# Splitting the normalized rows before they are stored, transposing them by DMA, and reordering the attention iterations and the opening

## What was changed

- The third norm's rows are scaled, split into a float16 high and low half by ScalarE and GpSimd (`xn3_h`), and stored side by side, 2 x 256 float16 per token in place of 256 float32: the same bytes.
- A slot's gathered rows are transposed by a DMA on SyncE's queue (`transpose_rows`), straight to the layout that the matmuls read. TensorE's transposes, ScalarE's rounding and VectorE's remainder of each slot are gone.
- The gate's operand is transposed by a DMA as well (`transpose_normed`), and the gate becomes 12 float16 products per sequence in place of 4 float32 ones. It stands early in SyncE's iteration and waits for the split rows.
- The order of the work in the attention iterations and in `first_fronts` is changed on all five queues. TensorE waits for the gate's weights later in the opening.

```diff
@@ -99,7 +99,7 @@
 
 
         entries = nc.dram_tensor("entries", [ENTRIES, 2], F32, kind="Internal").ap()
-        normed = nc.dram_tensor("normed", [B * S + SLOT, D], F32, kind="Internal").ap()
+        normed = nc.dram_tensor("normed", [B * S + SLOT, 2 * D], F16, kind="Internal").ap()
 
         gu_split = nc.dram_tensor("gu_split", [E, P, 2, NC * 2 * F], F16, kind="Internal").ap()
         down_split = nc.dram_tensor("down_split", [E, P, 2, FC * D], F16, kind="Internal").ap()
@@ -118,6 +118,7 @@
         mask_h = sb("mask_h", [B, S], F16)
         mask_bias = sb("mask_bias", [P, NT, B])
         wg_sb = sb("wg_sb", [P, NC, E])
+        wg_split = sb("wg_split", [P, 2, NC, E], F16)
         WQK, WK, WV1, WQ, WV2, WFC = range(6)
         HI, LO = 0, 1
...
@@ -266,8 +267,9 @@
         o_t = ab("o_t", [P, 2, HJ // 2, S])
         o_n = ab("o_n", [P, NT, D])
         o_nt = ab("o_nt", [P, NC, S])
-        xn3 = ab("xn3", [P, 2, NT, D])
-        xn3_t = ab("xn3_t", [P, NC, S])
+        xn3 = o_n
+        xn3_h = ab("xn3_h", [P, 2, NT, 2 * D], F16)
+        xn3_t = ab("xn3_t", [P, NT, 2 * NC, P], F16)
 
 
         attention.close()
...
+            def transpose_normed(c, p):
+
+                sp.wait_ge(xn3_lo, c + 2)
+                sp.sem_inc(sp_passed, 1)
+                sp.wait_ge(gate_ps, c + 1)
+                sp.sem_inc(sp_passed, 1)
+                sp.dma_start_transpose(xn3_t[:].rearrange("p t a n -> p (t a) n"),
+                                       xn3_h[:, p].rearrange("p t d -> p (t d)")).then_inc(xn3t_in, 16)
...
@@ -525,6 +534,9 @@
             def iteration(b, p, h, c, t, s, f, n):
                 if n:
                     load_pieces(b + 3, h + 1 + p, 1 - p)
+                if c:
+                    store_stream(b - 1)
+                    transpose_normed(b - 1, 1 - p)
                 if f and (not isinstance(b, int) or b + 4 < B):
                     load_next(b + 4, p)
                 if f:
@@ -539,26 +551,25 @@
                     stack_q_lo(b + 2, p)
                 if c:
                     store_normed(b - 1, 1 - p)
-                    store_stream(b - 1)
...
+            def transpose_rows(j, g):
+                sp.wait_ge(rows_in[j], 16 * g + 16)
+                sp.sem_inc(sp_passed, 1)
+                sp.dma_start_transpose(rows_t[:, j], rows[:, j]).then_inc(rows_t_in[j], 16)
...
+            def slot(s, j, g, weights, ahead):
 
                 if weights:
                     e, new = expert(s + STREAMS), other(s + STREAMS)
                     sp.wait_ge(gu_ps, FP * s + FP)
+                    transpose_rows(j, g + 1)
                     load_gate_up(e, j, new)
                     sp.wait_ge(down_ps, s + 1)
                     load_down(e, j, new)
@@ -647,7 +670,11 @@
                         entries_at(s + 2 * STREAMS, j)
...
                 rest(o_nt, o_nh, ont_sb, ont_lo, c)
 
+            def xn3_rest(c, p):
+                pool.wait_ge(xn3_hi, c + 1)
+                nc.gpsimd.tensor_tensor(xn3_h[:, p, :, D:2 * D], xn3[:], xn3_h[:, p, :, 0:D], ALU.subtract
+                                        ).then_inc(xn3_lo, 1)
+
             def split_lo(k, i):
                 pool.wait_ge(piece_hi, CHUNKS * k + i + 1)
                 pool.sem_inc(pool_passed, 1)
...
 
             def t_gate(c):
                 act.wait_ge(logits_sb, c + 1)
-                nc.scalar.activation(gexp[:], logits[:], ACT.Exp).then_inc(gexp_sb, 1)
+                nc.scalar.activation(gexp[:], logits[:], ACT.Exp, scale=1 / (RSCALE * PSCALE)).then_inc(gexp_sb, 1)
 
             def split_hi(k, i, p, u):
 
...
@@ -1239,8 +1283,6 @@
                                          scale=1 / (WSCALE * RSCALE)).then_inc(silu_sb, 1)
                     if f >= 1:
                         act_round(s, f - 1)
-                    if f == 1 and ahead:
-                        rows_round(s + 1, 1 - j % 2)
                     if f == 2 and j % 2 == 1:
                         result(s - 1, j - 1)
...
@@ -1869,11 +1918,6 @@
                     nc.vector.tensor_tensor(half_tab[:, 2, :, 0], half_last[:, :, 0], slot_ec[:, FULL - STREAMS:FULL],
                                             ALU.not_equal).then_inc(table_sb, 1)
 
-            def rows_rest(s, p):
-                vec.wait_ge(rhi_sb, s + 1)
-                nc.vector.scalar_tensor_tensor(rows_lo[:, p], rows_bank[:, 0:D].rearrange("p (c n) -> p c n", c=NC),
-                                               RSCALE, rows_hi[:, p], ALU.mult, ALU.subtract).then_inc(rlo_sb, 1)
-
             def act_rest(s, f):
                 vec.wait_ge(ahi_sb, FP * s + f + 1)
...
@@ -2198,16 +2238,13 @@
                 project(tail, o_nh, WFC, 0, OF_LO, stop=True)
                 project(tail, o_nh, WFC, 1, OF_HI + OF_LO, start=True, stop=True).then_inc(fc_ps, 1)
 
-            def t_xn3t(c, p):
-                pe.wait_ge(ln3_done, c + 1)
-                transpose_tiles(tail, xn3[:, p]).then_inc(xn3t_ps, 1)
-
             def t_gate(c):
-                pe.wait_ge(xn3t_sb, c + 1)
+                pe.wait_ge(xn3t_in, 16 * c + 48)
+                products = [(r, w, k) for r, w in ((HI, HI), (LO, HI), (HI, LO)) for k in range(NC)]
                 for t in range(NT):
-                    for k in range(NC):
-                        o = nc.tensor.matmul(tail[:, t * E:(t + 1) * E], xn3_t[:, k, t * P:(t + 1) * P], wg_sb[:, k],
-                                             start=(k == 0), stop=(k == NC - 1))
+                    for i, (r, w, k) in enumerate(products):
+                        o = nc.tensor.matmul(tail[:, t * E:(t + 1) * E], xn3_t[:, t, NC * r + k], wg_split[:, w, k],
+                                             start=(i == 0), stop=(i == len(products) - 1))
                 o.then_inc(gate_ps, 1)
 
             def t_rank(c):
...
@@ -2222,115 +2259,102 @@
 
             def iteration(b, p, h, c, t, s, f, n):
                 q = 1 - p
+                if f:
+                    f_xnt(b + 2)
                 if c:
                     t_half(b - 1, q, 0, s_ring[0])
-                if f:
-                    f_xnt(b + 2)
-                if c:
                     t_half(b - 1, q, 1, s_ring[1])
                 if f:
-                    f_k(b + 2)
+                    f_q1(b + 2)
                 if t:
                     pe.wait_ge(max_stacked[p], 16 * h + 16)
                     h_scores_t(b, p, 0, 0)
                     h_scores_t(b, p, 0, 1)
                 if f:
-                    f_q1(b + 2)
+                    f_k(b + 2)
+                    f_q1_rest(b + 2)
                 if c:
                     t_ont(b - 1)
                 if f:
                     f_k_rest(b + 2)
-                if t:
-                    h_scores_t(b, p, 1, 0)
-                if f:
-                    f_q1_rest(b + 2)
-                if t:
-                    h_scores_t(b, p, 1, 1)
-                if c:
-                    t_fc(b - 1)
+                    f_scores(b + 2)
                 if s:
                     h_scores(b + 1, q, h + p, 0, 2)
                 if c:
+                    t_fc(b - 1)
                     t_fc_rest(b - 1)
-                if f:
-                    f_scores(b + 2)
...
@@ -2386,50 +2409,43 @@
                 h_scores(b + 1, q, h + p, 15, 16)
                 h_max(b + 1)
 
+            def gate_ready():
+                pe.wait_ge(w_lo, 7)
+
             def first_fronts():
                 f_xnt(0)
+                f_k(0)
                 f_q1(0)
-                f_k(0)
+                f_k_rest(0)
                 f_q1_rest(0)
                 f_scores(0)
-                f_k_rest(0)
                 f_v1(0)
+                f_xnt(1)
+                f_v2(0)
...
                 f_probs_t(1)
...
+                f_xn2t(1)
                 h_scores(0, 0, 0, 0, 14)
-                f_xn2t(1)
+                f_q(1)
                 h_scores(0, 0, 0, 14, 16)
-                f_q(1)
+                f_q_rest(1)
                 h_max(0)
-                f_q_rest(1)
-
-            pe.wait_ge(gate_loaded, 16)
+
             attention_loop(pe, first_fronts, iteration)
 
-
-            def rows_transposed(s, j, g):
-                pe.wait_ge(rows_in[j], 16 * g + 16)
-                if isinstance(s, int) and s == 0:
-                    pe.wait_ge(on_sb, 2 * B - 2)
-                else:
-                    pe.wait_ge(rlo_sb, s)
-                for c in range(NC):
-                    o = transpose(rows_bank[:, c * P:(c + 1) * P], rows[:, j, c * P:(c + 1) * P])
-                o.then_inc(rt_ps, 1)
 
             def gate_up(s, j, f):
 
@@ -2441,10 +2457,10 @@
                     pe.wait_ge(qlo_sb, B)
                 else:
                     pe.wait_ge(exp_sb, 16 * B - 3 + f)
-                products = [(c, w, r) for c in range(NC) for w, r in ((HI, rows_hi), (HI, rows_lo), (LO, rows_hi))]
+                products = [(c, w, r) for c in range(NC) for w, r in ((HI, HI), (HI, LO), (LO, HI))]
```

(78 more changed lines are left out.)

385 lines of the change are left out of this document (191 added, 194 removed).

## The computation

```python
x = x + _L0_attn_ref(_layernorm(x), W_qk, W_v, alibi_slope)
x = x + _L0_xattn_ref(_layernorm(x), ctx, ctx, mask, wq, wk, wv, wfc)
x = x + _L0_ffn_ref(_layernorm(x), w_gate, w_gate_up, w_down)

# _L0_ffn_ref
gate_probs = jax.nn.softmax(x @ w_gate, axis=-1)
topk_vals, topk_idx = jax.lax.top_k(gate_probs, K)          # K = 2 of E = 8
...
gu = jnp.einsum('bsd,edh->ebsh', x, w_gate_up)              # D = 256, 2F = 2048
g, u = jnp.split(gu, 2, axis=-1)
expert_out = jnp.einsum('ebsf,efd->ebsd', silu(g) * u, w_down)
return jnp.einsum('bse,ebsd->bsd', gate_probs, expert_out)
```

## Baseline

| | |
|---|---|
| median of 3 runs | 1101.02 us (1100.15 to 1104.98) |
| the profiled execution | 1097.28 us, span 1095.5 us, granted TensorE clock 0.987 |
| busy: TensorE (PE) / weight load | 1026.1 us (94%) / 863.5 us (79%) |
| busy: VectorE, ScalarE, GpSimd | 648.0, 644.5, 519.5 us |
| DMA | 160.84 MB, mean 147 GB/s |
| chain that ended last, by engine | PE 81%, DMA 4%, DVE 4%, SyncE's queue 4%, ACT 3% |
| TensorE idle before its first transpose, released by the load of the gate's weights | 12.8 us |

### One profiled run, no edit

How to read it: one execution, slowest core, us unless ns; L and a number is a source line. 1 busy time by engine, 2 the same in 40 slices (tenths; PEclk the granted TensorE clock), 3 DMA queues, 4 the chain that set the end, 5 groups by cost and what they waited for, 6 DMA issues and landing times.

```text
span 1095.5 us, 36805 instructions
## 1 busy us (share of the span) xinstructions
PE 1026.1 (94%) x12856; PEld 863.5 (79%) x12856; DVE 648.0 (59%) x2144; ACT 644.5 (59%) x1410; POOL 519.5 (47%) x564
## 2 busy tenths in 40 slices
PE   4689999999999999978989999999999999999994
PEld 2456677767677666646988999999999999999984
DVE  5566777777777787874565444444444444444442
ACT  5678888888888888854443344343343343443431
POOL 4755677777777777523334323223223333223223
PEclk9989999999999999999999999999999999999998
DMA  5654667766666555359122543742635442215761
GB/s 179 208 191 154 179 184 183 183 183 169 174 172 182 168 178 159 100 196 345 41 31 36 150 116 77 248 144 53 199 75 162 135 144 34 34 29 149 299 217 16
DMA packets 92929, 160.84 MB, mean 147 GB/s; under 512 B 21184, under 2 KB 69376, under 8 KB 88000
## 3 DMA queue, kind: packets, MB, share of 16 engines
q1 hardware_dynamic: 77598, 141.83, 40.4%
q0 software_dynamic: 15248, 18.18, 9.8%
q10 hardware_dynamic: 18, 0.01, 0.0%
HBM read 270.75 MB, written 43.07 MB: 286 GB/s over the span
## 4 chain that ended last, share of the span: by engine, by line
PE 81%; DMA 4%; DVE 4%; SPq 4%; ACT 3%; issue 2%; POOL 1%; another core or an unknown queue 0%; ACTq 0%; DVEq 0%; POOLq 0%
PE t_ring L2461 15%; PE front L2461 15%; PE pv L2493 7%; PE s_ring L2493 7%; PE pv L2164 6%; PE s_ring L2131 5%; PE t_ring L2149 4%; PE front L2006 3%; PE front L2015 3%; DMA q_stack<-q_lo 2%; PE front L2064 2%; PE tail L2015 2%; PE s_ring L1993 2%; PE tail L1993 1%; PE tail L2209 1%
## 5 line engine op out<-in xcount | busy, mean ns | idle before, releaser
L881 POOL DMA_INDIRECT out<-y_sb,place_i x64 | 101.8, 1591 | 287.5 <-DVE y_sb L1901 92.7
L1377 DVE TENSOR_REDUCE nmax<-s_ring 128x2 f32<-128x512 f32 x256 | 167.3, 681 | 59.7 <-PE s_ring L2131 57.1
L2461 PE MATMUL t_ring<-rows_hi,wgu_sb 128*128 128x128 f16 x2048 | 193.9, 220 | 1.1 <-issue 1.1
L2461 PE MATMUL front<-rows_hi,wgu_sb 128*128 128x128 f16 x2048 | 192.4, 219 | 1.6 <-DVE rows_lo L1874 1.6
L1048 ACT ACTIVATE probs_t<-t_ring,mask_bias 128x512 f32<-128x512 f32 x256 | 167.1, 701 | 27.4 <-PE t_ring L2149 25.0
L2461 PE MATMUL t_ring<-rows_lo,wgu_sb 128*128 128x128 f16 x1024 | 179.3, 220 | 0.0
L2461 PE MATMUL front<-rows_lo,wgu_sb 128*128 128x128 f16 x1024 | 178.1, 219 | 0.0
L2461 PEld LDWEIGHTS front<-rows_hi,wgu_sb 128*128 128x128 f16 x2048 | 162.7, 98 | 3.9 <-DVE rows_lo L1874 2.1
L2461 PEld LDWEIGHTS t_ring<-rows_hi,wgu_sb 128*128 128x128 f16 x2048 | 163.6, 98 | 2.2 <-issue 0.6
L1238 ACT ACTIVATE silu_g<-t_ring 128x256 f32<-128x256 f32 x136 | 52.3, 384 | 164.0 <-PE t_ring L2461 148.1
L1238 ACT ACTIVATE silu_g<-front 128x256 f32<-128x256 f32 x136 | 52.0, 383 | 161.2 <-PE front L2461 143.9
(11 more groups left out here) (324 smaller groups left out, 2269.1 us busy)
## 6 DMA issues: line engine op xcount, KB each, us to landing
wgu_sb<-gu_split SPq DMA_DIRECT2D x68, 2048.0 KB
wd_sb<-down_split SPq DMA_DIRECT2D x68, 1024.0 KB
w_piece<-in_w_gu SPq DMA_DIRECT2D x32, 512.0 KB
gu_split<-w_halves SPq DMA_DIRECT2D x32, 512.0 KB, 3.8
w_piece<-in_w_down SPq DMA_DIRECT2D x16, 512.0 KB
down_split<-w_halves SPq DMA_DIRECT2D x16, 512.0 KB, 5.1
x_in<-in_x SPq DMA_DIRECT2D x16, 256.0 KB, 3.6
ctx_in<-in_ctx_t_in SPq DMA_DIRECT2D x16, 256.0 KB
```

What stands on the lines that cost most here:

```text
L881: nc.gpsimd.indirect_dma_start(out=out, out_offset=bass.IndirectOffsetOnAxis(ap=place_i[:, j:j + 1], axis=0), in_=y_sb[:, j], in_offset=No ...
L1377: nc.vector.tensor_reduce(nmax[:, n // HJ, :, n % HJ], s_ring[n % 2][:].rearrange("p (r k) -> p r k", r=2), AX.X, ALU.max, negate=True).th ...
L2461: o = nc.tensor.matmul(gu_ring[f][:, part * SLOT:(part + 1) * SLOT], wgu_sb[j][:, w, at:at + P], r[:, j % 2, c], start=(i == 0), stop=(i = ...
```

## A guess before measuring

TensorE was taken to bound slots and attention iterations; savings of 15.6 us (slots), 7.4 (normalized rows' transposes), 6 (gate) and 4 (opening) were summed to 33 us, giving 1068 us, range 1050 to 1086.

## Measured

About level: a run takes 0.3% less time than it did.

| | before | after |
|---|---|---|
| median of 20 runs each | 1100.57 us | 1096.68 us (1093.66 to 1105.30) |
| ratio after / before | | 0.997, 95% interval 0.9956 to 0.9985 |
| profiled execution, span | 1097.28 us, 1095.5 us | 1098.74 us, 1097.0 us |
| granted TensorE clock | 0.987 | 0.975 |

The change is worth 3.9 us, 33 were forecast.

The account below looks back on a forecast made before the run.

Parts of the forecast that it names:

- the 13 us counted there: Attention iterations: transposes of normalized rows leaving TensorE save 7.4 us over 16 sequences, the cheaper float16 gate 6 us.
- The slots: Slots: two float32 transposes leaving TensorE's queue save 0.23 us per slot, 15.6 us over 68 slots.
- The opening: Opening: TensorE, held by the gate's weights until 12.78 us with rows ready at 6.83, starts earlier; 4 us counted.
- What leaves TensorE's queue leaves the time: Slots and attention iterations: TensorE's removed work becomes time saved if the replacing DMA arrives before needed; 33 us in all.
- the reordering, counted as nothing either way: Attention iterations: reordering gains or costs nothing, as only 17.5 us of TensorE's time is idle there.
- The rival that was named: SyncE's queue: transposes awaiting split rows delay 14 iterations by 3 us each, adding 42 us, about 1110 us; slower 0.08.

## Review

### Why the prediction missed, point by point

The prediction took the work that leaves TensorE as time, 33 us in all, and named 1068 us. The kernel took 1096.7 us against 1100.6. The main cause is this: the saving of the slots (15 us) and of the opening (5 to 7 us) is real, the attention iterations gave nothing for the 13 us counted there, and their end gave 16 us back, the last four slots another 5. In the iterations TensorE's busy time did fall, by 8 us in 12 of them, but its idle time rose by 9. At their end the gate waits 5.5 and 9.1 us for rows that must be split by ScalarE and GpSimd, queue on SyncE and come back through the DMA. With TensorE's waits for these rows taken out in all sequences, the transposes still being issued, the time was 1088.1 us, 8.6 us less; with the last three sequences alone freed it was 1093.5 us, 3.2 us less. Both kernels route rows otherwise than the changed one, so that neither figure is a clean price of the wait: in the first, where all rows are routed otherwise, the last four slots alone are 6.1 us shorter.

In what follows "the maxima" are a pair of transposes that TensorE does once per iteration; they mark the same piece of work in each.

- **The slots: right.** Two float32 transposes of 0.23 us per slot, 68 slots, 15.6 us were forecast. From the first full slot's down product to the last one's the kernel before took 527.2 us and the changed one 512.5: 14.7 us less, 0.23 for each of 63 slots. Five variants of the changed kernel whose gate reads the real rows took between 512.4 and 512.9 there. TensorE was and is busy for all of the 340 us looked at. The DMA transposes arrive in time there.
- **The opening: right in kind, counted too small.** Four us were counted from TensorE's earlier start; it starts 5.3 us earlier (7.44 for 12.78 us), the lead is 5.5 us at the first maxima, and two iterations on it is 7.4 us.
- **The iterations: the step that failed.** "What leaves TensorE's queue leaves the time" was argued from TensorE's 96% share (372 of 390 us). But 12 iterations took 342.0 us where they had taken 341.0. Three measurements tell more. First, it was half wrong for the kernel before: with 0.87 us of other matmuls taken from each of its iterations it got 6.6 us faster, half of what left. TensorE, at 96% in a hand-woven loop over four in-order queues, was not the only bound: ScalarE was busy 332 of 390 us, and the chain of waits left TensorE at 203 us for ScalarE's `nmax_t` and SyncE's copies to `q_stack`, to come back at 211. Second, the reordering, counted as nothing either way, was the price of the new way to the gate: the changed kernel with the old order in its iterations, on all queues but SyncE's, and one placement of the splits in it, took 1200.1 us, and TensorE waited 91.6 us for the transposed rows. Third, the changed kernel is no longer bound by TensorE's work: with the same 0.87 us taken out it took 1104.8 us, 8.1 us more.
- **What holds the steady period now is not settled.** It is not the gate's wait: without it the period is still 28.2 us. With two scatters of 2.1 us moved out of the way of the split on GpSimd the period was 28.7 us, but the split then waited for ScalarE's half and came hardly earlier, so that this says nothing of GpSimd's queue. In the chain of waits VectorE stands about 2.5 us in most iterations (12.5 us in five waits from 168 to 338 us) at the low half of the keys; moving that was not tried.
- **The end of the attention part: not foreseen.** From the maxima at 452.27 us to the first slot's down product 69.0 us pass, before 52.8. The transpose of the last sequence but one takes 10.4 us to land there, behind 3 MB of weights in the same queue, and TensorE is busy 2.85 of 10 us; the granted clock is 0.50 in that stretch, its lower level of 1.2 GHz, and 0.83 in the next. But with these weights moved behind the transpose the time stayed at 1096.9 us: the wait moved to the gate before it and to the places behind it. With the last three gates freed from their waits this end took 55.0 us and the slots began 14 us earlier, but they then took 9 us more, and the median fell by 3.2 us only. Where they lose it is open but for one wait of 3.9 us for a slot's transposed rows.
- **The rival that was named was the right mechanism in the wrong place.** The prediction saw that the transposes stand in SyncE's queue ahead of the stacks and wait for the split rows, and priced it at 3 us in each of 14 iterations. The wait is there, 6.3 us per iteration, but in the new order TensorE hardly waits for what stands behind it; with the old order and a gate that waits for nothing, SyncE stood there 12.7 us per iteration and the time was 1148.4 us.
- **The last four slots** took 49.0 us in place of 43.6, and TensorE stands 5.0 us there ahead of their gate and up products, before 0.2. One candidate is SyncE's queue: from 1000 us on it stands for 21.7 us in four waits for gathered rows that its transposes need, and the last three loads of a slot's weights behind them go out at 1035, 1044 and 1050 us, before at 1026, 1034 and 1043. With the transposes put behind the weights of their slot these waits were 12.7 us and the four slots took 47.4, though the kernel took 1099.3 us. Against it speaks that with the gate freed in all sequences the queue stood 19.6 us and the four slots took 42.9, with other routing. The cause stays open.

The Trainium skill says that transposing DMAs are as fast as regular ones (Advanced Engine Details and Errata, section X-Bar Transpose (TRN2)). The trace comes near that for the transfer: in the median 3.2 us from issue to landing for 256 KB of rows, as against 2.9 to 3.0 us for a load of the same size. The largest single wait for such rows came from what stood before the transpose: its landing took 10.4 us there.

### What to carry to other kernels

Work that leaves a busy engine is time at most where nothing new must be waited for: in the full slots, whose rows are gathered four slots ahead, all of it came back, and in the attention iterations, where the result is needed a few microseconds later, none did. Before pricing a move from an engine to a DMA, write down the whole new way (who splits, whose queue issues, what stands ahead, how long to land) and put it beside the time between the last input and the first use. And an engine that is busy 96% of a loop over several in-order queues may still give back only half of what is taken from it: taking a like amount of other work out of the kernel before is a cheap way to find its price.

### What the runs showed of the hardware

The 84 transposes move 13.1 MB (173.95 against 160.84 MB) in 53,888 more packets (146,817 against 92,929), all of them under 512 B (75,072 against 21,184). The DMAs' busy share in the slots rose from 0.42 to 0.53, and TensorE didn't wait for it between 700 and 1040 us. In the median a transpose of 128 KB holds SyncE's queue for 1.2 us and one of 256 KB for 1.3, where a plain load of 256 KB holds it for 0.4; the longest took 3.8 and 3.5 us.
